# Twenty constant products of TensorE between the first expert layer and the next one

## The diff under test

Four groups of 12, 4, 3 and 1 constant products of 128x128 by 128x512 in bf16 are put into TensorE's order at planned times of 60.068, 63.183, 67.973 and 72.298. The first group comes right after the last down product of the first F0 layer, the second right after the transposes L1535 of q = 0, the third between xc of q = 1 and the transposes for the second F0 layer, and the last between the cumulated steps and the B by C product. They read two constants and write the bank of the gate products, which is free there; they wait until the constants are loaded and until the last gate product of the first F0 layer has been read. Nobody reads their result.

```diff
+        IDLE_MID = [(60.068, 12), (63.183, 4), (67.973, 3), (72.298, 1)]
         IDLE_EARLY = [(8.098, 4), (9.643, 3), (11.843, 7), (14.258, 7)]
...
+            def idle_mid():
+
+                for at, n in IDLE_MID:
+                    yield at
+                    pe.wait_ge(attn_loaded, ALL_ATTN)
+                    wait_gate_bank(pe, NSEQ * PER_STAGE["F0"])
+                    for _ in range(n):
+                        nc.tensor.matmul(gate_bank, identb[:, :], maskq[:, :], start=True, stop=True)
...
-            interleave(idle_early(), idle_late(), rows(), ...
+            interleave(idle_early(), idle_mid(), idle_late(), rows(), ...
```

More of the change, by code:

```diff
@@ L1676, in _ @@
             both = range(NSEQ)
-            interleave(idle_early(), idle_late(), rows(), logits(), gates_transposed(), experts_gate(), experts_up(), gates_spread(), experts_down(), mixer(),
+            interleave(idle_early(), idle_mid(), idle_late(), rows(), logits(), gates_transposed(), experts_gate(), experts_up(), gates_spread(), experts_down(), mixer(),
                        *(values(q) for q in both), *(attention(q) for q in both), *(weighted(q) for q in both))
```

## What the kernel has to compute

```python
# x: 16 sequences of 256 tokens, 128 features
x = x + 0.5 * L0_ffn(layernorm(x))    # "F0": 16 experts of 88, top 2
x = x + L0_attn(layernorm(x))         # "M": state-space mixer
x = x + 0.5 * L0_ffn(layernorm(x))    # "F0" again
x = x + 0.5 * L1_ffn(layernorm(x))    # "F1": 8 routed experts of 256, one shared
x = x + L1_attn(layernorm(x))         # "A": 16 heads of 8, causal
x = x + 0.5 * L1_ffn(layernorm(x))    # "F1" again

# the mixer, for one sequence
xBC  = prelu(conv4(u @ W_in1[...]))           # bc and xc in the kernel
dt   = softplus(u @ W_in1[...])
Y    = ssd(xBC, dt * A)                       # blocks by decay masks
h    = gelu(u @ W_in2.T) * Y
out  = (layernorm(h) * ln_g + ln_b) @ W_in3.T

# experts, F0
h   = silu(x @ W1[e]) * (x @ W3[e])
out = sum over e of gates[:, e] * (h @ W2[e])
```

## Where the time went without the edit

| what | value |
|---|---|
| time, median of 3 | 246.23 us (246.16 to 247.09) |
| profiled execution, its own time | 246.18 us |
| its span, slowest core (core 4) | 244.2 us |
| spans of all cores | 240.8 (core 6) to 244.2 us |
| busy share on core 4: PE, DVE, ACT, POOL | 91%, 74%, 61%, 55% |
| chain that ended last: PE, DVE, ACT, issue | 69%, 12%, 9%, 5% |
| granted clock, mean: core 4, core 0, core 6 | 0.978, 0.982, 0.986 |
| clock 64 to 70 us: core 4, core 0, core 6 | 0.68, 0.76, 0.50 |
| clock 70 to 76 us: core 4, core 0, core 6 | 0.75, 0.95, 0.94 |
| clock 76 to 82 us: core 4, core 0, core 6 | 1.00, 0.72, 1.00 |
| clock 176 to 186 us: core 4, core 0, core 6 | 0.83, 1.00, 1.00 |
| start of the second L1535 (q = 1): core 4, core 6 | 89.89, 88.20 us |

### One profiled run, no edit

The page is one execution under the profiler, slowest core; times in us unless marked ns, Lnnn a source line. Parts: engine busy times, 40 slices in busy tenths (PEclk is TensorE's granted clock), DMA queues, the critical chain, the costliest instruction groups (busy, mean ns, idle before and its releaser), DMA issues.

```text
span 244.2 us, 6486 instructions; the slowest of 8 cores (240.8 to 244.2 us)
## 1 busy us (share of the span) xinstructions
PE 223.2 (91%) x2463; PEld 173.2 (71%) x2463; DVE 181.9 (74%) x538; ACT 148.6 (61%) x256; POOL 135.0 (55%) x148
## 2 busy tenths in 40 slices
PE   6887999999498889899999999998999999999992
PEld 2345966878376668669899899645774587989892
DVE  1487877888648887887868977997649977887763
ACT  3347356999946856465665565368722699855551
POOL 2142633998946637549765651356801098666453
PEclk9999999999959999999999999999979999999999
DMA  6996796000000005000000000000000000000000
GB/s 138 277 359 202 198 320 246 0 4 0 1 3 0 0 0 171 7 0 3 1 4 3 0 3 0 3 3 1 3 0 3 0 3 4 3 4 21 3 0 24
DMA packets 7022, 12.28 MB, mean 50 GB/s; under 512 B 2256, under 2 KB 5072, under 8 KB 6480
## 3 DMA queue, kind: packets, MB, share of 16 engines
q1 hardware_dynamic: 6128, 10.48, 13.4%
q10 hardware_dynamic: 864, 1.40, 2.3%
HBM read 11.61 MB, written 0.26 MB: 49 GB/s over the span
## 4 chain that ended last, share of the span: by engine, by line
PE 69%; DVE 12%; ACT 9%; issue 5%; DVEq 2%; POOL 2%; ACTq 0%; POOLq 0%
PE set L1390 24%; PE bO L1443 13%; PE set L1327 5%; PE set L1465 3%; PE set L1557 2%; PE set L1553 2%; PE bT L1662 2%; PE set L1578 2%; PE set L1319 2%; ACT work_mem L813 2%; PE set L1524 2%; PE set L1513 2%; DVEq L921 1%; ACT xn L790 1%; DVE work_mem L1093 1%
## 5 line engine op out<-in xcount | busy, mean ns | idle before, releaser
L663 POOL TENSOR_TENSOR work_mem<-work_mem 128x512 f16<-128x512 f32 (+1 forms) x60 | 67.7, 1136 | 48.3 <-ACT work_mem L822 48.2
L813 ACT ACTIVATE work_mem<-set 128x512 f32<-128x512 f32 (+1 forms) x60 | 34.7, 579 | 30.7 <-PE set L1390 28.9
L822 ACT ACTIVATE work_mem<-work_mem 128x512 f16<-128x512 f32 (+1 forms) x60 | 36.5, 611 | 17.5 <-DVE work_mem L1093 9.8
L1093 DVE TENSOR_TENSOR work_mem<-work_mem,set 128x512 f32<-128x512 f32 (+1 forms) x53 | 35.5, 669 | 12.2 <-PE set L1390 10.5
L1443 PE MATMUL bO<-w2F1hi,work_mem 128*128 128x128 f16 x288 | 27.9, 219 | 1.7 <-DVE x L1141 1.7
L728 POOL TENSOR_TENSOR seq_mem<-work_mem,seq_mem 128x1024 f16<-128x1024 f32 x8 | 17.1, 2132 | 12.2 <-ACT seq_mem L903 11.5
L1443 PEld LDWEIGHTS bO<-w2F1hi,work_mem 128*128 128x128 f16 x288 | 20.0, 98 | 3.2 <-DVE x L1141 2.3
L1141 DVE SCALAR_TENSOR_TENSOR x<-bO,rgate,x 128x128 f32<-128x128 f32 x64 | 19.3, 343 | 2.9 <-PE bO L1443 2.8
L631 POOL TENSOR_TENSOR rstd<-vpe,neghalf 128x2 f32<-128x2 f32 x12 | 8.5, 709 | 21.6 <-DVE vpe L981 21.4
L1112 DVE TENSOR_TENSOR work_mem<-work_mem,set 128x512 f32<-128x512 f32 (+1 forms) x24 | 15.4, 641 | 3.9 <-PE set L1425 2.6
L790 ACT ACTIVATE xn<-x,shift,rstd 128x128 f32<-128x128 f32 x24 | 10.5, 484 | 10.2 <-DVE shift L995 10.2
(11 more groups left out here) (263 smaller groups left out, 580.0 us busy)
## 6 DMA issues: line engine op xcount, KB each, us to landing
conv_mem<-convw_dram SPq DMA_DIRECT2D x1, 2304.0 KB, 16.3
stage_mem<-w1g_dram SPq DMA_DIRECT2D x1, 1152.0 KB, 7.9
stage_mem<-w1u_dram SPq DMA_DIRECT2D x1, 1152.0 KB, 10.8
stage_mem<-w_dram SPq DMA_DIRECT2D x1, 1152.0 KB, 13.6
conv_mem<-spreadm_dram SPq DMA_DIRECT2D x1, 512.0 KB, 3.9
stage_mem<-w1g_dram SPq DMA_DIRECT2D x1, 448.0 KB, 9.1
stage_mem<-w_dram ACTq DMA_DIRECT2D x1, 448.0 KB, 11.0
stage_mem<-w1u_dram SPq DMA_DIRECT2D x1, 448.0 KB, 11.2
```

Source lines behind the costliest of these rows:

```text
L663: pool.tensor_tensor(ehh[1][:, g % HHDEEP, 0:w], eh[:, g % HDEEP, 0:w], ehh[0][:, g % HHDEEP, 0:w], ALU.subtract)\
L813: act.activation(eact[:, g % 2, 0:st.width], gate_bank[:, 0:st.width], func, scale=scale).then_inc(S["e_act_ready"], 1)
L822: act.activation(ehh[0][:, g % HHDEEP, 0:w], eh[:, g % HDEEP, 0:w], ACT.Copy).then_inc(S["e_hhi_ready"], 1)
L1093: return dve.tensor_tensor(dst, act_of(g), up, ALU.mult)
```

## A guess before measuring

The prediction took TensorE, through its clock, to bound the kernel: of 3.1 us regained, 1.4 to 2.5 us would be kept, so 246.2 - 2.0 = 244.2 us, range 242.5 to 246.3.

## Timing with the edit

Change in run time: -1.0%.

The changed kernel takes 243.53 us (median of 5, 243.48 to 244.48) beside 246.16 us before (245.88 to 247.09): ratio 0.9899, 95% interval 0.9879 to 0.9919, so 1.0% faster. The ratios leave out executions disturbed from outside, while the medians beside them count every execution, except in the first run with the last 8 products alone, where the one undisturbed time of four is given.

The account below looks back on a forecast made before the run.

Parts of the forecast that it names:

- The main cause: TensorE, idle on core 4 from 62.96 to 65.57 us, has half speed by 67.5 us, lasting to about 73 us.
- The direction and the size: Whole kernel: 246.2 to 244.2 us, with 1.4 to 2.5 us kept; chance of faster by over 0.5% 0.66.
- One piece of support for the size: Core 6, with an earlier low stretch covering less work, starts the second L1535 1.7 us ahead of core 4.
- The price of the first 16 products: First 12 fill 2.58 of 2.62 us idle, next 4 take 0.86 beside 0.79; path hardly delayed.
- The terms of the gain: TensorE regains 1.04 us on L1541, about 1.3 on L1489, 0.35 on transposes, 0.4 on L1502; second-layer transposes only 1.4 earlier.
- The single last product: The group of one, last of the 20 added products, was said to cost 0.2 us.
- what the last 8 products are for: After the first 12: 4 take 0.86 us beside 0.79 idle, 3 fall into a wait, the last costs 0.2.
- the way to a slower kernel: Remaining waits bring a low stretch anyway; last 8 products cost up to 0.43 us each, 247.6 us; chance of slower 0.08.
- a low stretch between 176 and 184 us: Late low clock at 176 to 186 us on core 4 may stay or move, taking back part of the gain.

## Afterwards

### Why the prediction held, and where a step was off

**The main cause.** Before the change TensorE ran at half clock for about 6.8 us in all between 64 and 82 us on seven of the eight cores (mean clock 0.92 over the 42 us from 58 to 100), and for half that on the eighth. The constant products keep it busy in its waits, so that it is granted full clock there on all cores. The stretch between the transposes of the mixer's rows for the first sequence and those for the second (L1535) falls from 24.27 us in the mean to 22.09 us, the same on every core, and the kernel from 246.16 to 243.53 us. The added waits and the order of the instructions don't do it: with the same 20 products cut from 512 to 16 columns the low clock was back and the kernel took 246.11 us beside 246.05 us before. The work of the products gives nothing by itself either: with the first 12 left out, the cores that happened to keep full clock behind an unfilled wait of 2.57 to 2.61 us took 22.08 to 22.13 us for the stretch, as with all 20. The Trainium skill says in "TensorE: Matmul & The Clock Gate", section "What's actually happening", that a clock gate holds TensorE at the low clock by default and that activity releases it; the granted clock of these runs, 0.50 behind the waits and 1.00 with them filled, agrees.

**The direction and the size were right.** The forecast was 244.2 us, within 242.5 to 246.3, from a gain of 1.4 to 2.5 us in this stretch. Measured were 243.53 us and, on core 4, 24.32 - 22.09 = 2.23 us in the stretch. One piece of support for the size was misread: core 6 starts its second L1535 1.7 us ahead of core 4, but not because its low stretch covered less work. It started the first one at 64.32 us for 65.57 already, and gains only 0.44 us in between (23.88 for 24.32).

**The price of the first 16 products was right.** One of 512 columns was taken as 0.215 us, 12 of them as filling 2.58 of a wait of 2.62 us. After the change the products end in time: the transposes behind them start at 65.64 us for 65.57, and the step of VectorE that releases them had come 0.07 us later as well.

**The terms of the gain missed both ways.** The prediction let the transposes for the second F0 layer (L1353 before, L1363 after) come earlier only by what the mixer's last product, L1541 (1.04), and the transposes before it (0.35) get back, 1.4 us, and counted the other half-clock products, those for bc (L1489) and xc (L1502), as lost in a wait. They came 1.82 us earlier on core 4, 73.82 for 75.64, by another sum. The transposes' 0.35 us gave nothing: L1541 starts 0.57 us behind their start in both kernels, since it waits for ScalarE's copy of the mixer's transposed rows (L863, L864 after), which ends at 67.41 us before and 67.49 after. L1541 itself shortened by 0.92 us in place of 1.04 and starts 0.07 us later. Before:

```profile
66.84 0.57 ACT L863 ACTIVATE seq_mem<-set 128x512 f32<-128x512 f32 x1
67.56 2.05 PE L1541 MATMUL set<-w3g,seq_mem 128*128 128x128 f32 x8
```

and after:

```profile
66.92 0.57 ACT L864 ACTIVATE seq_mem<-set 128x512 f32<-128x512 f32 x1
67.63 1.13 PE L1551 MATMUL set<-w3g,seq_mem 128*128 128x128 f32 x8
```

The rest stands in VectorE's order. The transposes for the second F0 layer need VectorE's shift (L995), and ahead of the shift VectorE has the activation of bc (L1165, L1168), which needs L1489 by way of ScalarE (L834). The timeline of DVE on core 4, before:

```profile
71.83 0.16 DVE L981 TENSOR_REDUCE vpe<-mv 128x2 f32<-128x4 f32 x1
72.85 0.48 DVE L1165 TENSOR_SCALAR conv_mem<-set,slope 128x256 f32<-128x256 f32 x1 [0.87 <-ACT set L834]
73.43 0.88 DVE L1168 SCALAR_TENSOR_TENSOR conv_mem<-set,conv_mem 64x256 f32<-64x256 f32 x2
74.34 0.33 DVE L995 TENSOR_SCALAR shift<-mv,rstd 128x1 f32<-128x1 f32 x2
75.39 0.70 DVE L1175 SCALAR_TENSOR_TENSOR set<-set,xbias 128x512 f32<-128x512 f32 x1 [0.26 <-PE set L1502]
```

and after:

```profile
70.97 0.16 DVE L982 TENSOR_REDUCE vpe<-mv 128x2 f32<-128x4 f32 x1
71.04 0.47 DVE L1166 TENSOR_SCALAR conv_mem<-set,slope 128x256 f32<-128x256 f32 x1
71.61 0.88 DVE L1169 SCALAR_TENSOR_TENSOR conv_mem<-set,conv_mem 64x256 f32<-64x256 f32 x2
72.52 0.33 DVE L996 TENSOR_SCALAR shift<-mv,rstd 128x1 f32<-128x1 f32 x2
73.24 0.69 DVE L1176 SCALAR_TENSOR_TENSOR set<-set,xbias 128x512 f32<-128x512 f32 x1
```

L1541 gave 71.83 - 70.97 = 0.86 us. The other 0.96 us is VectorE's wait of 0.87 us for bc, which is gone, and 0.09 us of smaller steps. GpSimd's result (rstd), which the shift needs too, was there at 72.76 us before, so it wasn't what held the shift until 74.34. So L1489 counted too, by way of two other engines. The Trainium skill, same page, section "Architectural detail: the array is 16× 32×32, not 1× 128×128", calls VectorE strictly first in, first out; the two timelines agree, since the shift follows the activation of bc in both.

A further 0.35 us came the same way behind the transposes. VectorE has the bias step of xc (L1175) ahead of the step that the next products, the logits, wait for, and its wait of 0.26 us for L1502 is gone too. The logits of the second F0 layer come 0.86 + 0.96 + 0.35 = 2.17 us earlier. Before:

```profile
78.14 0.20 PE L1367 MATMUL bT<-wrs,xhi 128*128 128x16 f16 x2 [0.87 <-DVE xlo L1005]
```

and after:

```profile
75.97 0.19 PE L1377 MATMUL bT<-wrs,xhi 128*128 128x16 f16 x2 [0.29 <-DVE xlo L1006]
```

The single last product, taken as a cost of 0.2 us, lies in this wait, of which 0.29 us are still left: it cost nothing.

**One step was wrong: what the last 8 products are for.** The prediction blamed the low clock on the one wait of 2.6 us and took the groups of 3 and 1 as cost, in a wait at best. It did name a low stretch from the waits that remain as the way to a slower kernel, but not that the 3 and 1 are what keeps it away. The trace before showed such a stretch already: on cores 0, 1 and 3 the clock was back at 1.00 from 72 to 76 us and fell again after 76 (0.72 in the mean of 76 to 82 us), behind waits of 0.68 to 0.69 us, which end between 73.5 and 74.9, and of 0.52 us, which end between 75.7 and 77.0. With the first 12 alone the kernel took 244.78 us beside 246.05: on three of eight cores the clock fell between 75 and 76.5 us, behind waits of only about 0.86 and 0.52 us. With 12, 3 and 1 it took 244.01 us beside 246.88, as good a ratio (0.9889) as all 20 (0.9899), with no low stretch there on any core. With 12 and 4 it took 245.65 beside 246.88, with one on four cores. So the 3 and 1 carry about half of the gain, and nothing shows that the 4 are needed: they fill a wait of 0.8 us that did no harm when left. The price of that way to a slower kernel, up to 0.43 us for each of the last 8 products and 247.6 us in all, didn't show either: with those 8 alone a low stretch did come, on five cores in one profile and on three in another, and the kernel still took 245.71 us beside 246.88.

**What lies outside the stretch moved too.** On core 4 the whole span fell by 3.8 us, 244.2 to 240.4: 2.23 us in the stretch, 1.64 us in a low stretch between 176 and 184 us that it had before and not after, less 0.07. Another core has a late one after: core 0, the slowest, 154.3 us from its second group of transposes to its end beside 152.6 or 152.7 on the rest. Two windows of it:

```profile
172.00:176.00 4.00, 3.83 (x107) 3.25 (x105) 3.72 (x5) 1.48 (x3) 1.99 (x1) 1.00 0.00 0
176.00:180.00 4.00, 4.00 (x30) 3.03 (x27) 1.18 (x4) 0.47 (x2) 0.00 (x0) 0.57 0.02 4
```

The prediction said that it may stay, or move to another core, and take back part of the gain. It moved and took nothing back: it costs 1.6 to 1.7 us on the slowest core in both profiles, so it cancels in the difference. Of the 2.7 us between the two slowest cores' spans (244.2 and 241.5 us) 2.2 lie in the stretch; the other 0.5 us is a head start, since core 0 after comes to its first mixer transposes at 65.08 us and core 4 before at 65.57. The products put ahead of these transposes don't delay or advance them, and such starts differ by 1.8 to 1.9 us between cores in either profile, so this part is luck. What sets the late stretch off wasn't tried.

### What to carry to other kernels

Look at the granted clock in windows on all cores before counting a wait as free: here filling waits that other engines set, and leaving their ends where they were, gave 2.2 us, since TensorE had half clock behind them. Fill them with constant products sized to fit the wait, and then look again, since TensorE at full clock ends its other work sooner and can wait longer elsewhere: with the first 12 alone the wait ahead of the second F0 layer's transposes was 0.87 us on core 3, where it was 0.69 us before. The four products in such waits added about as much as the twelve in the long one gave. Work that gets faster off the chain can still count where another engine has its result to handle ahead of the chain's next step, as here by 0.96 and 0.35 us.

### What the runs showed of the hardware

- A fall of the clock needs no long wait. With the first 12 products alone TensorE was 2.61 of 4 us busy with no wait over 0.9 us, and had half clock from 76 us on core 3, for 3.4 us; core 1 in the same execution had the same waits (0.86 and 0.52 us) and kept full clock.
- The same wait is not punished each time. With the last 8 alone, the first wait of 2.57 to 2.62 us is there on all cores; in two profiles three and five of eight cores kept full clock behind it. One core of one profile doesn't tell whether a wait has to be filled.
- With every core at full clock the stretch took 22.08 to 22.10 us on all eight; the spread of 1.6 us between cores before (23.38 to 25.02) went with the low stretches of the clock.
